# New orders of joins, scores, gate rows and residuals in an adaptive layer norm transformer block on eight cores

## What was changed

Only orders on the engines' queues change, and four warming transposes are dropped; no operation of the computation is added or removed.

- The matmul that spreads the attention gate over the rows (`gate_rows(0)`) goes behind `values(1)`, into bank PJ, and TensorE waits for its copy only before the projections of unit 0.
- `pv` of a pair's second head goes ahead of the next pair's first `turn`, and so do its copy's and its join's neighbours: the lower half of head 0 is copied and joined at the end of its own unit, and that of head 1 at the start of the next unit.
- Scores, row maxima, looks, the products of SB and CB, the residuals of the first half and the moments take new places; `second_norm(1)` goes ahead of `zero_point(10)`.

```diff
--- before.py
+++ after.py
@@ -46,7 +46,7 @@
 OVER_PAIRS = 7
 
 WIDE = 64
-WARM_START, WARM_ROWS, WARM_SCALE, WARM_NORM, WARM_KEYS = 84, 2, 8, 16, 4
+WARM_START, WARM_ROWS, WARM_SCALE, WARM_NORM = 84, 2, 8, 16
 
 
 def use_of(pair, qk):
@@ -465,7 +465,7 @@
             def gate_rows(g, bank):
 
                 if g == 0:
-                    pe.wait_ge(exp_done, 2)
+                    pe.wait_ge(gate_step, 1)
                 pe.wait_ge(diag_done, g + 1)
                 pe.matmul(bank, ones[:, :], gate_diag[:, :], start=True, stop=True).then_inc(gate_mm, 1)
 
@@ -659,16 +659,14 @@
                 project(1, 0, (part,))
             projection(0, 0, 0, (2,))
             projection(1, 0, 0, (2,))
-            keep_warm(WARM_KEYS)
             projection(0, 1, 0, (0, 2, 1))
             projection(1, 1, 0)
             scores(0, 0)
             scores(0, 1)
             mod_columns(GA, PJ, 0)
             values(0)
-            gate_rows(0, SC[0])
             values(1)
-            pe.wait_ge(gate_done, 1)
+            gate_rows(0, PJ)
             scores(1, 0)
             scores(1, 1)
             values(2)
@@ -679,28 +677,33 @@
 
                 if u == 0:
                     pe.wait_ge(v_done, 3)
+                if u:
+                    pv(u - 1, 1, 0)
+                    pv(u - 1, 1, 1)
                 turn(u, 0, 0)
                 if u == 0:
                     pe.wait_ge(v_done, ST)
                 turn(u, 0, 1)
                 if u == 0:
+                    pe.wait_ge(gate_done, 1)
                     projection(2, 0, 1)
                     projection(2, 1, 3)
-                if u:
-                    pv(u - 1, 1, 0)
-                    pv(u - 1, 1, 1)
+                if u == 1:
+                    scores(2, 1)
+                if u == 2:
+                    scores(3, 1)
+                if u == 4:
+                    scores(5, 1)
+                    flag_turn(0)
                 if u == 1:
                     projection(3, 1, 7)
-                    scores(2, 1)
                 if u == 2:
                     pe.wait_ge(pj_done, 8)
                     mod_columns(GB, PJ, 0)
-                    scores(3, 1)
                 if u == 3:
                     pe.wait_ge(mod_col, 3)
                     mod_columns(CB, PJ, 0)
                 if u == 4:
-                    flag_turn(0)
                     output(0, range(0, 2))
                 if u == 5:
                     output(1, range(0, 2))
@@ -729,7 +732,7 @@
                     up(0, 1, general, 1)
                 if u < 3:
                     scores(u + 2, 0)
-                if 2 <= u < 6:
+                if u in (2, 4, 5):
                     scores(u + 2, 1)
 
             for u in range(7):
@@ -846,7 +849,7 @@
             def gate_copy(g):
 
                 act.wait_ge(gate_mm, g + 1)
-                act.activation((gate_b if g else gate_a)[:, :], PVB if g else SC[0], ACT.Copy).then_inc(gate_done, 1)
+                act.activation((gate_b if g else gate_a)[:, :], PVB if g else PJ, ACT.Copy).then_inc(gate_done, 1)
 
             def normalise2(half):
 
@@ -912,16 +915,15 @@
             proj_hi(1, 1)
             exps(0, range(4))
             v_his(0)
+            v_his(1)
             gate_copy(0)
-            v_his(1)
             mod_scaled(GB)
             v_his(2)
-            mod_scaled(SB)
             v_his(3)
 
             for u in range(7):
                 if u:
-                    lower_half(u - 1, 0)
+                    lower_half(u - 1, 1)
                 weights_hi(u, 0, 0)
                 if u < 4:
                     exps(u + 1, (0,))
@@ -933,11 +935,9 @@
                 else:
                     exps(u + 1, (2,))
                 if u == 0:
-                    mod_scaled(CB)
+                    mod_scaled(SB)
                     proj_hi(2, 0)
                     proj_hi(2, 1)
-                if u:
-                    lower_half(u - 1, 1)
                 if u == 1:
                     proj_hi(3, 1)
                 weights_hi(u, 1, 0)
@@ -950,8 +950,13 @@
                     exps(u + 1, (3,))
                 if u == 0:
                     proj_hi(3, 0)
+                lower_half(u, 0)
+                if u == 0:
+                    mod_scaled(CB)
                     look(0)
+                elif u == 1:
                     look(1)
+                    look(2)
                 elif u < 6:
                     if u >= 3:
                         exps(u + 2, (0,))
@@ -962,10 +967,9 @@
                     second_hi(0)
 
             act.wait_ge(scales_ready, 2)
-            lower_half(6, 0)
+            lower_half(6, 1)
             weights_hi(7, 0, 0)
             weights_hi(7, 0, 1)
-            lower_half(6, 1)
             look(7)
             tanh_of(0, 0)
             weights_hi(7, 1, 0)
@@ -977,11 +981,11 @@
             lower_half(7, 1)
             look(8)
             tanh_of(0, 2)
+            look(9)
             hidden_hi(0, 2)
-            look(9)
             tanh_of(0, 3)
+            look(10)
             hidden_hi(0, 3)
-            look(10)
             tanh_of(0, 4)
             hidden_hi(0, 4)
             gate_copy(1)
@@ -1245,33 +1249,30 @@
             dve.wait_ge(bv_loaded, 16)
 
             for u in range(7):
+                if u:
+                    join_halves(u - 1, 1)
                 if u == 4:
                     group_look(0)
-                if u:
-                    join_halves(u - 1, 0)
-                if u in (5, 6):
-                    residual(u - 5)
-                if u == 6:
-                    moments(0)
                 weights_lo(u, 0, 0)
                 weights_lo(u, 0, 1)
                 row_recips(u + 1, 0)
+                if u == 4:
+                    group_flag(0)
+                    row_maxima(5, 1)
                 if u == 0:
                     mod_added(GB)
                     proj_lo(2, 0)
                     split_lo(3, 0)
                     proj_lo(2, 1)
-                if u == 4:
-                    group_flag(0)
-                if u:
-                    join_halves(u - 1, 1)
+                if u == 1:
+                    row_maxima(2, 1)
+                if u == 2:
+                    row_maxima(3, 1)
                 if u == 1:
                     mod_added(SB)
                     proj_lo(3, 1)
-                    row_maxima(2, 1)
                 if u == 2:
                     take_columns(GB)
-                    row_maxima(3, 1)
                 if u == 3:
                     take_columns(CB)
                 if 3 <= u < 6:
@@ -1283,15 +1284,19 @@
                 if u < 4:
                     row_recips(u + 1, 1)
                 if u == 0:
+                    split_lo(3, 1)
                     proj_lo(3, 0)
+                join_halves(u, 0)
                 if u == 2:
                     take_columns(SB)
+                if u in (4, 5):
+                    residual(u - 4)
+                if u == 5:
+                    moments(0)
                 if u < 3:
                     row_maxima(u + 2, 0)
-                if 2 <= u < 6:
+                if u in (2, 4, 5):
                     row_maxima(u + 2, 1)
-                if u == 1:
-                    split_lo(3, 1)
                 if u == 6:
                     normalise2(0)
                     modulate2(0)
@@ -1299,10 +1304,9 @@
 
             def second_part(general):
 
-                join_halves(6, 0)
+                join_halves(6, 1)
                 weights_lo(7, 0, 0)
                 weights_lo(7, 0, 1)
-                join_halves(6, 1)
                 gated(0, 0, general, 0)
                 weights_lo(7, 1, 0)
                 weights_lo(7, 1, 1)
@@ -1311,8 +1315,8 @@
                 join_halves(7, 1)
                 gated(0, 2, general, 2)
                 gated(0, 3, general, 3)
+                group_look(1)
                 residual(2)
-                group_look(1)
                 gated(0, 4, general, 4)
                 group_flag(1)
                 residual(3)
@@ -1538,9 +1542,9 @@
                 if u == 4:
                     zero_point(3)
                     bias_x(1)
+                    zero_point(4)
                 if u == 5:
                     attended(4)
-                    zero_point(4)
                 if u == 6:
                     attended(5)
                     second_lo(0)
@@ -1559,8 +1563,8 @@
             hidden_lo(0, 4)
             zero_point(8)
             zero_point(9)
+            second_norm(1)
             zero_point(10)
-            second_norm(1)
             for m in (5, 6, 7):
                 hidden_lo(0, m)
             second_lo(1)
```

## What the kernel has to compute

```python
def block(x, c):                                    # x: 8 x 512 x 512, c: 8 x 512
    sa, ca, ga, sb, cb, gb = modulation(silu(c) @ wmod)    # 6 vectors of 512 for each item
    ga, gb = clamp_away_from_zero(ga), clamp_away_from_zero(gb)   # sign * max(abs, 0.25)
    h = layernorm(x) * (1 + ca) + sa
    q, k, v = h @ Wq + bq, h @ Wk + bk, h @ Wv + bv  # 8 heads of 64
    feats = softmax(q @ k.T / sqrt(64)) @ v          # for each head
    x = x + ga * (feats @ Wo + bo)
    h = layernorm(x) * (1 + cb) + sb
    gate, up = silu(qlinear(h, wq_gate)), qlinear(h, wq_up)       # int32 weights less 128, scaled; 1408 hidden
    return x + gb * qlinear(gate * up, wq_down)
```

## Baseline

| what | value |
|---|---|
| time before, median of 3 | 218.91 us (218.83 to 219.18) |
| the profiled execution: time, span of its slowest core | 218.48 us, 216.6 us |
| spans of the eight cores | 213.5 to 216.6 us |
| mean granted TensorE clock of the cores | 0.968 to 0.976 |
| PE busy | 188.3 us (87%) |
| DVE, ACT, POOL busy | 123.3, 114.5, 107.4 us (57%, 53%, 50%) |
| one copy of a lower half (L824), one join (L1109) in the chain, near 104 us | 0.39 us, 0.49 us |
| the products of SB on DVE (L1130, L1132) in the chain, near 74 us | 1.24 us, 1.06 us |

### One profiled run, no edit

One profiled execution on the slowest core, in us unless ns is written; L12 is line 12 of the kernel. 1 busy time (PEld: TensorE's weight loads), 2 busy tenths in 40 slices (PEclk: granted clock), 3 DMA queues, 4 the chain that ended last, 5 costly groups with the idle time before them and its releaser, 6 DMA issues.

```text
span 216.6 us, 3205 instructions; the slowest of 8 cores (213.5 to 216.6 us)
## 1 busy us (share of the span) xinstructions
PE 188.4 (87%) x1188; PEld 159.6 (74%) x1188; DVE 123.4 (57%) x221; ACT 114.5 (53%) x234; POOL 107.1 (49%) x151
## 2 busy tenths in 40 slices
PE   6997999599797858977698965899798999999992
PEld 6996687267685647865576745899598989999881
DVE  0586979406585787576737786653557512445312
ACT  2055385427978666486739677766526400444300
POOL 1103000898132449685946569858695732333420
PEclk9999999979999996699879999999999999999999
DMA  4999999970540077440404040000000001100011
GB/s 77 262 296 326 304 318 213 293 247 2 150 141 3 2 179 256 141 152 0 145 0 145 3 147 0 3 2 0 0 3 0 0 3 48 48 3 0 0 50 56
DMA packets 8562, 21.76 MB, mean 100 GB/s; under 512 B 864, under 2 KB 864, under 8 KB 8544
## 3 DMA queue, kind: packets, MB, share of 16 engines
q1 hardware_dynamic: 8544, 21.52, 32.9%
HBM read 20.47 MB, written 1.05 MB: 99 GB/s over the span
## 4 chain that ended last, share of the span: by engine, by line
PE 51%; DVE 21%; ACT 12%; POOL 5%; issue 5%; DMA 3%; SPq 1%; DVEq 0%; ACTq 0%; POOLq 0%
PE banks L616 14%; PE banks L636 5%; PE banks L635 5%; PE banks L446 4%; ACT square_out L843 4%; PE banks L485 4%; PE banks L499 3%; PE banks L548 3%; DVE negmax L1085 3%; PE banks L530 3%; PE banks L511 3%; DMA xr<-x 3%; ACT wmod_stage L830 2%; PE banks L512 2%; DVE wmod_stage L1045 2%
## 5 line engine op out<-in xcount | busy, mean ns | idle before, releaser
L1372 POOL TENSOR_SCALAR pr<-pr,rinv 128x512 f32<-128x512 f32 x32 | 24.2, 771 | 31.0 <-DVE rinv L1090 31.0
L616 PE MATMUL banks<-h_hi,w_ff 128*128 128x256 f32 x176 | 28.4, 283 | 0.0
L616 PE MATMUL banks<-h_lo,w_ff 128*128 128x256 f32 x176 | 28.3, 283 | 0.0
L816 ACT ACTIVATE pt_hi<-banks 128x512 fp32r<-128x512 f32 x32 | 19.0, 596 | 15.5 <-PE banks L499 15.4
L1494 POOL TENSOR_TENSOR g_lo<-g,g_hi 128x256 fp32r<-128x256 f32 x22 | 16.2, 735 | 21.3 <-ACT g_hi L885 21.3
L1085 DVE TENSOR_REDUCE negmax<-banks 128x2 f32<-128x1024 f32 x16 | 19.2, 1218 | 10.4 <-PE banks L485 10.4
L511 PE MATMUL banks<-pt_hi,v_sb 128*128 128x256 f32 x64 | 18.1, 314 | 7.9 <-DVE a L1109 7.9
L1098 DVE TENSOR_TENSOR pt_lo<-banks,pt_hi 128x512 fp32r<-128x512 f32 x32 | 21.6, 684 | 5.9 <-ACT pt_hi L816 5.7
L616 PEld LDWEIGHTS banks<-h_hi,w_ff 128*128 128x128 f32 x176 | 24.4, 191 | 0.2
L616 PEld LDWEIGHTS banks<-h_lo,w_ff 128*128 128x128 f32 x176 | 24.3, 192 | 0.0
L810 ACT ACTIVATE pr<-banks,negmax 128x512 f32<-128x512 f32 x32 | 22.0, 689 | 3.0 <-DVE negmax L1085 3.0
(11 more groups left out here) (138 smaller groups left out, 389.3 us busy)
## 6 DMA issues: line engine op xcount, KB each, us to landing
w_raw<-w_ffn SPq DMA_DIRECT2D x11, 768.0 KB, 6.0
wmod_stage<-wmod SPq DMA_DIRECT2D x4, 1024.0 KB, 17.6
wmod_stage<-wmod SPq DMA_DIRECT2D x8, 256.0 KB, 8.3
xr<-x SPq DMA_DIRECT2D x4, 256.0 KB, 5.1
w_stage<-w_q SPq DMA_DIRECT2D x2, 512.0 KB, 7.6
w_stage<-w_k SPq DMA_DIRECT2D x2, 512.0 KB, 9.5
w_stage<-w_v SPq DMA_DIRECT2D x2, 512.0 KB, 13.4
w_stage<-w_o SPq DMA_DIRECT2D x2, 512.0 KB, 12.5
```

Of the source, the lines that this page charges most:

```text
L616: mm = pe.matmul(bank[:, j * HALF:(j + 1) * HALF], lhs, rhs, start=(n == 0), stop=(n == KT * parts - 1))
L816: act.activation(pt_hi[:, w, 2 * jj:2 * jj + 2, :], TB[n % 2].rearrange("p (j s) -> p j s", s=HALF), ACT.Copy).then_inc(pt_hi_done, 1)
L1372: pool.tensor_scalar(row_, row_, rinv[:, u % 2, n:n + 1], 1.0, ALU.mult, ALU.mult)\
```

## Measured

Run time went down by 4.4%.

The changed kernel takes 209.42 us (median of 4, 209.24 to 211.24), the kernel before 218.87 us on the same chip (218.66 to 219.18). The ratio is 0.9564 (95% interval 0.9546 to 0.9583), or 9.5 us less. The forecast was 210.5 us, with a range of 206.0 to 216.0.

What follows compares the result with a forecast made beforehand. PE was taken as only partly the limit, as it keeps running out of released work. Gains of 4.0 + 3.5 + 2.0 + 1.0 = 10.5 us, less 2 us for moved waits, gave 210.5 us, range 206.0 to 216.0.

Steps and rivals of the forecast that it cites:

- The gate rows: At the attention gate rows, behind the second value tile: 2.2 us of wait and 1.8 us of clock gained.
- The joins: PE's waits for joins (7.9 us in seven places) and once 2.3 us for divided rows: net gain 3.5 us.
- the danger: Between turns, fillers are gone, so turns will wait for their low parts; counted inside the net 3.5 us.
- The residuals: Earlier residuals and moments, ahead of the second norm: 1 us gained.
- The SB sums: In unit 1, products of SB stand ahead of the low part the scores need, which keeps about 2 us of wait.
- Unit 3: About 0.4 us of join wait stays per unit, more in unit 3, which has no filler.
- The clock: Low clock after PE's waits, some 5 us lost: 2 us gained back, beside 1.8 us at the gate rows.
- The 2 us taken off the sum: Deducted from the summed gain of 10.5 us for waits that move to ScalarE and VectorE.
- The other side, 221 us: Early joins meet too little filler, each unit waits over 1 us, clock falls more often: 221 us; slower given 0.09.

## Looking back

### Why the forecast of 210.5 us held, and which of its steps did not

The measured time is 209.42 us against 218.87, and the forecast 210.5, inside its range. The total came close partly by luck, as errors of its terms cancelled. The step that failed most is the one that gave the order of the joins a gain of its own, 3.5 us: by itself the order has none.

**The main cause.** Two parts carry the 9.5 us. The gate rows, moved behind the second value tile, are worth 4.3 us in the changed kernel (4.8 ± 1.2 by the mean span of the cores): with them alone put back the kernel took 212.6 us (median) where the kernel before took 217.8. The other 5.2 us come from three moves together, the joins, the scores with their row maxima, and the residuals with the moments. Put one after another on the kernel before, they brought the mean core span, against that of the kernel before, to +0.6 us (joins alone), -2.3 us (with scores) and -4.6 us (with residuals). With the joins' order alone put back in the changed kernel it took 217.0 us, 0.8 us under the kernel before on the same chip, so 8.7 of the 9.5 us were lost. That kernel still had the gain at the gate rows, 4 us at 43 us into the run, and lost most of it later, with join waits of 10.6 us in all beside the 7.9 us of the kernel before. So the gate rows' gain reaches the end only where the later stages keep it, and what they are worth alone on the kernel before was not measured.

**The gate rows: right in total.** The forecast said 2.2 us of wait and 1.8 us of clock, 4.0 in all; 4.3 us were measured. The wait of 2.17 us is gone from the trace. The split is less sure: with the gate rows back, PE idled 2.6 us more and was busy 1.1 us longer, by the mean of the cores in the profiles. In the kernel before, filling the wait with 16 transposes kept the clock at 1.00 in this stretch on all eight cores, but the mean span of the cores was only 0.3 ± 0.8 us under that of before. So 1.8 us of clock saved in one stretch can't be booked to the end by itself.

**The joins: right in direction for PE's waits, wrong as a gain of their own.** The forecast read 7.9 us of PE's waits for joins as queueing on ScalarE, and counted 3.5 us net for removing most of it. The queueing is real: with the old order in the changed kernel a copy of 0.38 us stood behind 2.55 us of scaling and 1.47 us of a look, and PE waited 2.74 us. But with the joins' order alone on the kernel before, the join waits fell from 7.9 to 3.0 us and the time did not fall (ratio 1.0027, 0.9996 to 1.0058). PE then waited 2.4 us for low parts behind a residual (1.0 before), 2.4 us for exponentials (1.1 before) and 2.6 us for the flag, and the mean clock went from 0.974 to 0.955. PE's idle time in the profiles, by the mean of the cores, fell by 0.7 us and its busy time rose by 0.6 us. With ScalarE's copy and VectorE's join of a first head alone moved to the end of its own unit, and PE's order left, every join wait was gone and the gain was 1.6 us (2.3 ± 0.5 by the spans). The forecast did name the danger, that fillers between turns are gone and turns will wait for low parts. It booked that inside a net of 3.5 us, where it was enough to cancel the whole gain until scores and residuals moved too.

**The residuals: a term that was under-sized.** They were booked at 1 us before the second norm. Added to joins and scores they gave 1.9 us by the times: the wait in unit 6 fell from 2.42 to 1.21 + 0.26 us, and the clock behind it, 0.79 or less on five of eight cores, stayed at 1.00 on all four cores that can be compared.

**The SB sums: right.** The forecast kept about 2 us of wait in unit 1 because the SB sums stand ahead of the last low part of the keys; the trace shows 2.61 us. That it can't be had by a swap was not foreseen: with the low part first, the join behind the same sums held PE for 2.85 us, and the kernel was no faster (spans -8.4 ± 0.7 us against before, beside -10.0 ± 1.0). VectorE, busy without a gap from 70.6 to 76.4 us, is the limit there.

**Unit 3: right.** It was said to have no filler between its two value products, and the one join wait that the slowest core still shows is there, 2.04 us.

**The clock: over-booked.** The forecast gave the clock 1.8 + 2.0 = 3.8 us. The loss by the clock, (1 - clock) x span, fell from 6.0 to 3.9 us, so 2 us. Waits gave more in its place: PE's idle time fell by 28.3 - 22.1 = 6.2 us. Two falls of the clock stay in the attention part on every core, one behind unit 1's wait of 2.6 us and one behind unit 3's join wait of 2.0 us on four cores, at the wait of 1.7 us ahead of the first output products on the other four. The 2 us taken off the sum for waits that move to ScalarE and VectorE covered this, so the errors of the terms partly cancelled, which is luck and no merit of the sum.

**The other side, 221 us, did not come.** Its mechanism did: the joins' order alone shows it, with more falls of the clock, though the time then only stays where it was.

The Trainium skill, page "Trainium Architecture — The Big Picture", section "Inside one NeuronCore", says that each engine has its own instruction stream and that only semaphores tie them. The 2.74 us show what it means here: a short copy that PE needs is as late as everything written ahead of it on ScalarE.

### What to carry to other kernels

A wait that a trace shows says what is late, not what its removal is worth: of 7.9 us of join waits, taking away 4.9 was worth nothing and taking away all of them 1.6 us, until the operations that ended last behind them moved too. When an order on one engine changes, list what used to fill the gap it leaves, and move the work on the other engines that must now be ready earlier; test the moves one after another, since taking one away from the finished kernel (8.7 us lost) and adding it alone (nothing) can both mislead. A helper matmul whose input comes late goes behind work that is ready: in the finished kernel that part paid the 4 us that its wait and the slow matmuls behind it had cost.

### What the runs showed of the hardware

A wait of 2.16 us with PE idle was followed by a lower clock on six of eight cores in the kernel before (0.59 to 0.79 from 40 to 48 us) and on none of the eight when transposes filled it. The same wait left the clock at 1.00 on two cores of before, 5 and 7, on cores 0, 1 and 2 of the changed kernel with its gate rows put back, and on cores 4 and 6 of the kernel before with the joins' order alone. So the wait by itself does not decide, and it is not always the same cores that are spared. Keeping the clock up in one stretch did not raise the mean clock of the whole (0.977 beside 0.976), and a later fall can cost more instead: in the kernel before, core 5 has no fall at the gate rows and 0.57 from 80 to 88 us, where core 0, which has one, shows 0.79. A forecast for this kernel would have done better to book the clock from whole-span means, not from one slow stretch.
